# Transformer decoder with routed experts: GpSimd makes the low parts of the maxima before, not after, the power of y's norm

## What was changed

The last operation of `std_y`, with the wait for its input, becomes a function of its own, `power_y`, and `max_low`, which works on a group three rounds younger, comes between the two. The order on the semaphores of each piece is the same.

```diff
                 v.tensor_scalar(u[:, :], ss[g.par][:, :], 1.0 / D, EPS, ALU.mult, ALU.add).then_inc(*po_t.done("eps2"))
                 v.tensor_tensor(sc[g.par][:, :, 1], ve["T"][g.par][:, :], rs["T"][g.par][:, :], ALU.mult
                                 ).then_inc(*po_t.done("std"))
+
+            def power_y(g):
+                u = ve["U"][g.par]
                 wait(po, po_t, g.n, "eps2")
                 v.tensor_tensor(sc[g.par][:, :, 0], u[:, :], half[:, 0:J], ALU.pow).then_inc(*po_t.done("pow2"))
 
@@
                 stage(g, 4, divide)
                 stage(g, 6, std_y)
                 stage(g, 3, max_low)
+                stage(g, 6, power_y)
                 stage(g, 0, std_x)
                 stage(g, 7, scatter_rows)
                 stage(g, 4, std_x1)
```

## What the kernel has to compute

```python
x = x + self_attention(layernorm(x))            # 16 heads of 8, rotary, causal softmax
x = x + cross_attention(layernorm(x), ctx)      # o = (Q K^T / dk) V, no softmax
#   inside: ln_g * (z - mean(z)) * rsqrt(var(z) + 1e-5) + ln_b   of z = residual + o
x = x + experts(layernorm(x))
#   expert = argmax(x @ centroids.T), one of 8
#   h = relu(norm(x) @ w1[e].T + b1[e]);  y = x + h @ w2[e].T + b2[e]
#   out = sigmoid(affinity) * y + (1 - sigmoid(affinity)) * x
```

## Where the time went without the edit

| | |
|---|---|
| median of 3 runs | 590.49 us (590.38 to 592.5) |
| profiled execution | 591.85 us, its span 590.0 us |
| mean granted TensorE clock | 0.974 |
| TensorE busy | 536.6 us (91%) |
| VectorE busy | 484.0 us (82%) |
| ScalarE busy | 459.8 us (78%) |
| GpSimd busy | 421.3 us (71%) |
| the chain that ended last | PE 39%, POOL 26%, issue 18%, DVE 9% |

### One profiled run, no edit

The page is one execution under the profiler, slowest core; times in us unless marked ns, Lnnn a source line. Parts: engine busy times, 40 slices in busy tenths (PEclk is TensorE's granted clock), DMA queues, the critical chain, the costliest instruction groups (busy, mean ns, idle before and its releaser), DMA issues.

```text
span 590.0 us, 28714 instructions
## 1 busy us (share of the span) xinstructions
PE 536.6 (91%) x9869; PEld 430.0 (73%) x9869; DVE 484.0 (82%) x1756; ACT 459.8 (78%) x1266; POOL 421.3 (71%) x824
## 2 busy tenths in 40 slices
PE   4788899999999999999999999988658999999993
PEld 2556577677777776677777777766447999999993
DVE  2877899899989999899989998986758777777772
ACT  2776677788878887788878887885438999999992
POOL 3333589888989889888998888977874555554553
PEclk9999999999999999999999999999659999999997
DMA  5420111112221231112311121101022222222210
GB/s 176 60 80 29 29 41 39 58 57 85 85 58 57 73 98 57 57 58 73 97 39 40 45 71 41 30 22 37 11 74 70 81 76 69 72 71 64 79 46 9
DMA packets 55196, 35.59 MB, mean 60 GB/s; under 512 B 14976, under 2 KB 50433, under 8 KB 55056
## 3 DMA queue, kind: packets, MB, share of 16 engines
q1 hardware_dynamic: 50160, 24.44, 15.5%
q0 software_dynamic: 4320, 8.66, 4.3%
q10 hardware_dynamic: 576, 0.66, 0.4%
HBM read 24.46 MB, written 9.74 MB: 58 GB/s over the span
## 4 chain that ended last, share of the span: by engine, by line
PE 39%; POOL 26%; issue 18%; DVE 9%; ACT 2%; SPq 1%; DMA 1%; POOLq 1%; DVEq 1%; ACTq 0%
PE side L914 10%; PE quad L903 5%; PE side L903 5%; POOL pay L1790 4%; POOL qk L1723 3%; POOL on L1738 2%; DVE mx L1317 2%; PE quad L673 2%; POOL rs_T L1752 2%; POOL yg L1778 2%; PE quad L705 2%; POOL expert_rows L1818 2%; PE side L729 2%; POOL x L1761 2%; PE quad L891 1%
## 5 line engine op out<-in xcount | busy, mean ns | idle before, releaser
L1854 POOL DMA_INDIRECT out<-yo,rb x71 | 69.8, 983 | 66.8 <-DVE yo L1677 63.0
L992 ACT ACTIVATE ex<-qk,cf 128x512 f32<-128x512 f32 x128 | 85.7, 724 | 0.0
L1818 POOL DMA_INDIRECT expert_rows<-pay,sli x64 | 65.6, 1025 | 22.7 <-issue 15.6
L1317 DVE TENSOR_REDUCE mx<-quad 128x16 f32<-128x1024 f32 x64 | 74.9, 1212 | 8.0 <-PE quad L673 7.7
L914 PE MATMUL side<-w,hT 128*128 x568 | 75.6, 276 | 1.6 <-DVE hT L1459 1.6
L914 PEld LDWEIGHTS side<-w,hT 128*128 128x128 f32 x568 | 69.1, 192 | 2.4 <-issue 2.4
L1015 ACT ACTIVATE prob<-quad 128x1024 f32<-128x1024 f32 x64 | 62.1, 1024 | 6.3 <-PE quad L713 5.5
L1449 DVE TENSOR_SCALAR xh<-rb 128x128 f32<-128x128 f32 x71 | 24.4, 346 | 24.3 <-issue 24.3
L729 PE MATMUL side<-prob,vau 128*32 128x64 f32 x2048 | 41.8, 222 | 2.3 <-ACT prob L1015 2.1
L673 PE MATMUL quad<-ex,qk 32*64 32x256 f32 x1024 | 40.2, 389 | 3.9 <-issue 3.3
L1112 ACT COPY w1b<-w 128x512 f32 x71 | 43.5, 612 | 0.0
(11 more groups left out here) (242 smaller groups left out, 1632.8 us busy)
## 6 DMA issues: line engine op xcount, KB each, us to landing
rb<-expert_rows SPq DMA_DIRECT2D x71, 68.0 KB, 1.8
xin<-in_x SPq DMA_DIRECT2D x32, 128.0 KB, 2.8
cin<-in_ctx SPq DMA_DIRECT2D x32, 128.0 KB, 3.3
xr<-in_x SPq DMA_DIRECT2D x32, 128.0 KB, 2.3
w<-in_w1t SPq DMA_DIRECT2D x8, 256.0 KB, 3.4
w<-in_w2t SPq DMA_DIRECT2D x8, 256.0 KB, 3.5
out<-yo,rb POOLq DMA_INDIRECT x71
expert_rows<-pay,sli POOLq DMA_INDIRECT x64, 3.0
```

What stands on the lines that cost most here:

```text
L992: act(ex[g.par][:, i, :, :].rearrange("p a t -> p (a t)"), qk[g.par][:, :, :].rearrange("p a t -> p (a t)"), ACT.Copy, scale=own4[:, i:i + ...
L1317: v.tensor_reduce(mx[g.par][:, 2 * h_:2 * h_ + 2, :], quad[:, 2 * h_:2 * h_ + 2, :].rearrange("p r (h k) -> p r h k", k=SQ), AX.X, ALU.max ...
L1818: v.indirect_dma_start(out=rows, out_offset=bass.IndirectOffsetOnAxis(ap=sli[g.par][:, j:j + 1], axis=0), in_=pay[g.par][:, j, :], in_offs ...
L1854: v.indirect_dma_start(out=o_rows, out_offset=bass.IndirectOffsetOnAxis(ap=number, axis=0), in_=yo[b.c % 4][:, :], in_offset=None, bounds_ ...
```

## Measured

Change in run time: +1.2%.

The changed kernel took 598.64 us (median of 10 runs, 597.15 to 602.2), the kernel before, in 10 runs, 592.6 us. The ratio is 1.0116, with a 95% interval of 1.0093 to 1.014: slower by 1.2%, about 6.9 us by that ratio (the two medians lie 6.0 us apart). The prediction was 592.0 us with a range up to 597.0, so the time lies above the range.

The account below looks back on a forecast made before the run. The prediction took GpSimd to set the pace, with TensorE almost full and coupled to it at the low parts. It added 1.5 us (0.05 us over 29 rounds) to 590.5 us: 592.0 us, range 587.0 to 597.0.

Parts of the forecast that it names:

- TensorE could gain little: In the loop of rounds, TensorE's transposition would start some 0.2 us sooner and gain no more, its earlier work filling the time.
- VectorE would start its sum about 0.5 us later: The power would end near 324.65, not 324.03; VectorE, starting on its result at 324.23, would start about 0.5 us later.
- VectorE, busy 82% of the span, should take most of the 0.5 us: In each round VectorE would absorb most of its 0.5 us later start, being busy 82% of the span.
- the term of 0.05 us a round: The part of VectorE's delay put through to the time: 0.05 us a round, 1.5 us over 29 rounds.
- GpSimd's ring from low part to low part holds the same operations: GpSimd's round would stay at 12.02 us and set the pace, against about 11.8 us for TensorE's.
- The wait comes ahead of the power, once, and is not repeated: After a late high part, GpSimd's wait would come once, ahead of the power, and not be repeated; no size given.
- the forecast's strongest way to slower: Ten rounds waiting for high parts each push the 0.71 us power back: 7.1 us, 597.6 us; slower by over 0.5%: 0.34.

Follow-up runs that it names:

- the late power and the sum freed: On the changed kernel, VectorE's x2_sum multiplies by a tile of ones and no longer waits for the power: 593.66 us, ratio 1.0012 to the kernel before.

## Afterwards

### Why the prediction was wrong

The change puts 0.25 us of low parts ahead of a 0.71 us power on GpSimd. The prediction was 592.0 us, no change by the bound; the measured time is 598.64 us, 1.2% slower (0.9% to 1.4%).

The main cause is the reader of the power. VectorE's sum (L1389) waited for it in 30 rounds, 19.4 us in all, against 2.4 us before. With that one wait taken away and GpSimd's late power left in place, the kernel took 593.66 us, 0.1% above the kernel before (from 0.1% below to 0.35% above). With the same wait taken away and the power early it took 592.95 us. With the power made another stage later, and its reader waiting, it took 627.63 us, 5.6% slower.

Point by point:

- That TensorE could gain little was right. Its wait for the low parts fell from 6.8 to 3.6 us, and nothing of it was seen in the time.
- That VectorE would start its sum about 0.5 us later was right in kind and somewhat small: it waits 0.63 us in an ordinary round (the length that most of the rounds have).
- "VectorE, busy 82% of the span, should take most of the 0.5 us" is the step that failed, and with it the term of 0.05 us a round. What the waiting reader cost is 598.64 less 593.66, 5.0 us, or about 0.17 us a round over 29 rounds, an estimate from the two medians. The 82% is a mean over the whole span; between two low parts of the kernel before VectorE was busy 11.14 of 11.92 us (93%). And its delay didn't need to fill VectorE's own slack to cost something: the sum moved onto a power of GpSimd (L1713), which went from 0.71 to 0.84 us. GpSimd sets the pace of an ordinary round, and the round went from 11.92 to 12.05 us. Over the 21 rounds of a profile that aren't among the seven longest, the loss is 3.2 us (2.3 us in a second profile). In five kernels, with the power early or late, the ordinary round was 11.88 to 11.92 us where L1713 took 0.71 us, 12.01 where it took 0.79 and 12.05 where it took 0.84. The Trainium skill has the rule: SBUF — State Buffer, "Who interferes with whom", says that a VectorE instruction with two inputs in SBUF contends with a GpSimd instruction that reads SBUF. The sum and L1713 are such a pair, and the stretched 0.84 us agree with it; but in other rounds the two overlap and L1713 stays at 0.71 us, so the overlap alone doesn't tell the price.
- "GpSimd's ring from low part to low part holds the same operations" was right in the operations and wrong in the time, by those 0.13 us. The stretching was there to be seen: in the 12.02 us round that the forecast was worked out from, L1713 took 0.80 us.

```profile
312.49 0.80 POOL L1713 TENSOR_TENSOR rs_L<-ve_L,half 128x2 f32<-128x2 f32 x1
```

- "The wait comes ahead of the power, once, and is not repeated" left out that the longest rounds would grow. They did, but by another way than the forecast's strongest way to slower had it (each of 10 waits pushes the 0.71 us power back, 7.1 us, 597.6 us). In the changed kernel the seven longest rounds took 92.8 us, against 89.1 us for the same rounds before. TensorE stops in most of the seven in the middle of the matmuls for the maxima, and those stops grew from 2.5 to 5.1 us in all. Without the first, the other six took 75.9 us before, 80.2 us in the changed kernel and 78.5 us with the late power and the sum freed. So some 2 us go with the late power itself and 1.7 us with its waiting reader, and in the time of the kernel with the sum freed at most 2.1 us (0.35%) of the first are seen. That its 597.6 us lies near the measured time is chance.
- The forecast started from 590.49 us, a median of three runs; ten runs gave 592.6 us. That is 2 us of the distance, but not of the ratio.

What stays open: how the loss divides exactly. The runs' times give the waiting reader 4.8 to 6.9 of the 6.9 us. In the profiles the 27 rounds from the second on took 327.9 us before, 329.9 us with the late power and the sum freed, and 335.4 and 334.4 us in the changed kernel: 4.5 to 5.5 us for the reader and 2.0 us for the place of the power. (The first of the 28 stands apart: with the sum freed TensorE's granted clock was 0.97 in it and 1.00 in the others.) That the stretched power alone is the loss in ordinary rounds rests on its agreement over five kernels; the run that moved that operation out of the way (606.43 us) closed another ring and couldn't confirm it. Why TensorE stops in the long rounds, and why the stops last longer with the late power, wasn't tried.

### What to carry to other kernels

When two operations of an engine are swapped, ask who reads the one that is put back, and how much idle time that reader has in the stage itself, not over the span. Look also at what the delayed reader will then run beside: here its delay agrees best with a loss on the other engine. In a software pipeline, follow each ring once around: the late result, its reader, what stands behind the reader in its engine's order, who waits for that, and the way back to the next result. There can be several such rings. Making the power one stage later closed one through VectorE's rotation, TensorE's scores and the maxima (627.63 us). Taking 1 us of work out between the power and GpSimd's own wait for VectorE's statistics closed another (606.43 us, 1.3% above the changed kernel).

### What the hardware showed that was not expected

A VectorE operation of two elements per partition can take 0.71 us. In the kernel with GpSimd's 0.73 us addition L1761 (128x256) moved behind the low parts, L1522 (a tensor_scalar, 0.17 us in the kernel before) had a median of 0.710 us: it started just behind L1761 and ended with it. In the same section of SBUF — State Buffer the Trainium skill says that tensor_scalar can enter a mode that uses the port pair shared with GpSimd, and that the second to issue blocks until the first is done; the 0.71 us agree. Beside another GpSimd operation as long, nothing of it is seen: in the changed kernel L1522 starts 0.03 us behind the 0.71 us power of 128x2, and takes 0.18 us:

```profile
195.22 0.71 POOL L1776 TENSOR_TENSOR sc<-ve_U,half 128x2 f32<-128x2 f32 x1
195.25 0.18 DVE L1522 TENSOR_SCALAR sli<-slf 128x2 int32<-128x2 f32 x1
```

GpSimd's 0.71 us power (L1713) took 0.79 to 0.84 us beside VectorE's two-input sum in some alignments and 0.71 us in others: in the kernel before it started 0.28 us after the sum and was not stretched, in the changed kernel 0.08 us after it and was.
